# Half of a tile's second product moved ahead of the node's mix on TensorE

### What is the reference?

```python
xn = _layernorm(x)
x = x + gnn(xn, src, dst, edge_weight) + mix(xn)
# gnn: neighbour sum over edges, two products, leaky relu, row norm
# mix: q = softmax(q) * SCALE; out = (q @ context) @ Wout; layernorm * gamma
# ffn, on layernorm(x): for each expert e
h = gelu(einsum('end,edh->enh', xe, W1) + b1)
y = einsum('enh,ehd->end', h, W2) + b2          # the second product
out = (weights[:, :, None] * sel).sum(axis=1)   # top 2 of 8 experts
```

### Which lines change?

The first 24 matmuls of the second product of tile `j - 1` are issued after the last quarter of tile `j`'s first product and ahead of the mix. The other 24 stay at the end of the pass. No instruction is added or removed, and the other engines' programs are the same.

```diff
-        def tile_down(j):
-            for half in range(2):
+        def tile_down(j, halves=(0, 1)):
+            for half in halves:
                 down(j, 0, hhl, banks[5], j + 1, range(half * HC // 2, (half + 1) * HC // 2))
...
             if j is not None:
                 tile_up(j, 3)
+            if j is not None and not_first(j):
+                tile_down(j - 1, (0,))
             node_mix(n)
             if i is not None:
                 edges(i, 2)
                 edges(i, 3)
             if j is not None and not_first(j):
-                tile_down(j - 1)
+                tile_down(j - 1, (1,))
             if e is not None:
                 expert_bias(e)
```

### What does the profiler show before the change?

How to read it: one execution, slowest core, us unless ns; L and a number is a source line. 1 busy time by engine, 2 the same in 40 slices (tenths; PEclk the granted TensorE clock), 3 DMA queues, 4 the chain that set the end, 5 groups by cost and what they waited for, 6 DMA issues and landing times. The chain is left out here.

```text
span 1940.0 us, 43810 instructions
## 1 busy us (share of the span) xinstructions
PE 1468.9 (76%) x13365; PEld 1213.3 (63%) x13365; DVE 1308.7 (67%) x4191; ACT 808.4 (42%) x1694; POOL 1137.4 (59%) x1093
## 2 busy tenths in 40 slices
PE   2459967787799989989898989998998655767620
PEld 1237756566577777777777777877776544655520
DVE  6955557777788888888878888888886583434300
ACT  1424423333455555555555554555555332332310
POOL 0446577777777777777777777777760023343244
PEclk9869966666788899888888888888888877888865
DMA  6654447877676676766777766676764557676643
GB/s 205 219 166 139 131 119 264 276 259 250 189 222 209 212 217 219 220 209 214 221 221 223 222 210 208 215 217 209 214 216 137 175 168 252 213 258 205 171 55 38
DMA packets 186710, 387.40 MB, mean 200 GB/s; under 512 B 28509, under 2 KB 135023, under 8 KB 170271
## 3 DMA queue, kind: packets, MB, share of 16 engines
q1 hardware_dynamic: 128380, 244.76, 39.2%
q0 software_dynamic: 54528, 139.13, 24.9%
q10 hardware_dynamic: 3746, 2.83, 0.5%
HBM read 313.62 MB, written 72.98 MB: 199 GB/s over the span
## 5 line engine op out<-in xcount | busy, mean ns | idle before, releaser
L673 POOL DMA_INDIRECT got<-xn_table,idx x832 | 859.8, 1033 | 368.1 <-issue 231.0
L1588 PE MATMUL bank<-arena,stage 128*128 128x256 f16 x1968 | 284.3, 303 | 0.1
L1588 PEld LDWEIGHTS bank<-arena,stage 128*128 128x128 f16 x1968 | 217.0, 112 | 58.2 <-issue 11.2
L1588 PE MATMUL bank<-hot,got 128*128 128x64 f16 x4992 | 191.5, 199 | 65.5 <-DMA got<-xn_table,idx 59.7
L1588 PEld LDWEIGHTS bank<-hot,got 128*128 128x128 f16 x4992 | 178.4, 102 | 84.5 <-DMA got<-xn_table,idx 70.3
L1588 PE MATMUL bank<-stage,arena 128*128 128x256 f16 x1968 | 223.2, 274 | 5.3 <-DMA stage<-w_table 5.3
L708 POOL DMA_INDIRECT acc<-y_table,dabT x98 | 98.0, 1000 | 194.8 <-DMA out_dram<-acc 137.4
L1588 PEld LDWEIGHTS bank<-stage,arena 128*128 128x128 f16 x1968 | 190.7, 98 | 28.1 <-issue 5.6
L1832 PE MATMUL bank<-ident,arena 128*128 128x128 f32 x224 | 50.7, 368 | 145.4 <-DMA arena<-slots 107.8
L684 POOL DMA_INDIRECT slots<-row,slot x98 | 101.4, 1034 | 95.7 <-DVEq L1338 67.0
L835 ACT ACTIVATE arena<-bank,dabT 128x256 f32<-128x256 f32 x328 | 133.3, 472 | 55.9 <-PE bank L1588 55.4
(11 more groups left out here) (298 smaller groups left out, 3064.9 us busy)
## 6 DMA issues: line engine op xcount, KB each, us to landing
stage<-w_table SPq DMA_DIRECT2D x96, 1024.0 KB, 7.0
stage<-in_L_ffn_W_dram SPq DMA_DIRECT2D x16, 1024.0 KB, 12.0
w_table<-arena SPq DMA_DIRECT2D x16, 1024.0 KB, 5.8
arena<-w_table SPq DMA_DIRECT2D x16, 1024.0 KB, 6.9
arena<-slots SPq DMA_DIRECT2D x56, 260.0 KB, 3.5
got<-xn_table,idx POOLq DMA_INDIRECT x832, 3.1
y_table<-xin SPq DMA_DIRECT2D x41, 256.0 KB
arena<-in_L_ffn_b_dram SPq DMA_DIRECT2D x56, 128.0 KB, 5.8
```

What stands on the lines that cost most here:

```text
L673: pool.indirect_dma_start(out=got[h][:, k, :], out_offset=None, in_=xn16_table[:, :], in_offset=bass.IndirectOffsetOnAxis(ap=idx[h][:, k:k ...
L1588: return pe.matmul(o, lhsT, rhs, start=start, stop=stop, **kw)
```

### What were the times without the change?

| what | value |
| --- | --- |
| time, median of 3 (lowest to highest) | 1940.92 us (1935.58 to 1946.92) |
| profiled execution, time and span | 1941.81 us, 1940.0 us |
| PE busy | 1468.9 us (76%) |
| DVE busy | 1308.7 us (67%) |
| POOL busy | 1137.4 us (59%) |
| ACT busy | 808.4 us (42%) |
| mean granted clock of TensorE | 0.823 of full |

### What was expected?

The prediction took a loop through TensorE and VectorE, not either engine alone, to bound the passes with expert tiles. It summed 1941 + 50 + 15 - 4 = 2002 us, with a range of 1975 to 2024 us.

### Faster or slower?

Slower: a run takes 3.6% more time than it did.

The changed kernel took 2011.55 us (median; 2008.72 to 2012.83) against 1940.57 us for the kernel before in the same set of runs: 71 us more, a ratio of 1.0362 with a 95% interval of 1.0329 to 1.0395. The profiled execution took 2010.3 us with a span of 2008.5 us, at a mean granted clock of 0.824 (0.823 before).

What follows compares the result with a forecast made beforehand.

Steps and rivals of the forecast that it cites:

- The loop, read from who waits for whom: In expert-tile passes: TensorE 15.1 us from transposes to mix, then VectorE 10.4 us to its read, 25.5 us a pass.
- 2.7 us more ahead of the mix: On TensorE ahead of the mix: 24 of the 48 matmuls that took 5.41 us add 2.7 us to the loop.
- 0.6 us back at ScalarE's root: On VectorE: its wait for ScalarE's square root, 0.6 us a pass, ends before the later mix, leaving 2.1 us growth.
- 50 us for 24 passes and 15 us for 15 others: Passes where TensorE waited for the read grow 2.1 us each; the other 15 take half, 1 us each.
- 4 us back from a higher clock: Over the kernel: a busy share that falls may buy some granted clock back, 4 us taken off.
- The strongest way to the other side: Longer slack behind the mix takes in gather waits and slow-clock stretches, clock rises; near 1930 us (faster by over 0.5%: 0.04).

### Why was the prediction right, and where its terms were off?

**The main cause.** The kernel takes 71 us more (1940.57 to 2011.55 us) because the first 24 of the 48 matmuls of an expert tile's second product, 2.7 us a pass, now stand ahead of the mix (the node's linear attention), in the one part of the pass in which TensorE is waited for. A pass is a loop: TensorE leads up to the mix, VectorE takes the mix through two norms, the edge sums and the split to its read of the second product, and the next tile's transposes wait for that read. With the same first half as a piece of its own, but right behind the mix, the kernel took 1941.99 us (ratio 1.0011, interval 0.9996 to 1.0026): not the cut of the product and not ScalarE's earlier release, but the place ahead of the mix costs.

**The loop, read from who waits for whom: right in the main.** The forecast held that neither engine alone is the limit, but a loop through both: 15.1 us of TensorE from the transposes to the mix and 10.4 us of VectorE from there to its read. The kernel before was not quite as regular: its transposes waited for that read in 25 of the 39 passes with a second product, in 7 for the transfer of the expert rows (by 0.2 us in the pass behind the one that was read, where the read had ended 0.25 us earlier) and in 7 for nothing; and TensorE had one gap of 0.26 us on its way to the mix. In the changed kernel VectorE's waits for the mix rose from 53.7 to 151.3 us and TensorE's for VectorE's read from 35.9 to 95.8 us, while all engines became less busy. Two variants bear out the two parts. With the whole product ahead of the mix the kernel took 2142.79 us, 131 us more than with half of it; the other 2.7 us in 39 passes are 105 us of these. And with TensorE's idle time filled with matmuls whose result nobody uses (filler), which held its clock at 1.00, two instructions of VectorE (weighted masks for the edges) moved from behind the mix into its wait for the mix made a pass 0.9 to 1.0 us shorter (1988.15 to 1959.39 us). The Trainium skill, in the page "Perfetto Trace Analysis", section "Optimization Strategies", says to work on the engines that block the critical path when the matmul engine sits idle for them; the moved masks agree with it (29 us less) where the clock was held, and did not show it without filler (2008.87 us, 3 us less than the changed kernel), where the granted clock in the passes fell from 0.87 to 0.81.

**2.7 us more ahead of the mix: right.** TensorE's way from the transposes to the end of the mix went from 15.1 to 17.6 us in the pass read, and on average over the passes from 540 to 1460 us from 14.9 to 17.5 us, 2.6 us more.

**0.6 us back at ScalarE's root: right, and a little more.** The forecast took off VectorE's wait for a square root of ScalarE, which would end before the later mix does. That wait is gone. VectorE's way from the start on the mix to the read of the product went from 9.6 to 9.8 us down to 8.9 us; 0.6 us of it is the root; of the rest, some instructions were shorter, such as the first of the expert gates (0.43 us in some passes before, 0.21 us after), and why is open.

**50 us for 24 passes and 15 us for 15 others: the sum was near, the split was wrong.** I counted 2.1 us for each pass in which TensorE waited for VectorE's read, and took the others as another kind, with half the cost. They are not: the 39 passes grew by 1.81 us on average (70.6 us in all). The 25 in which the transposes had waited for the read grew by 44 us together, 1.8 us each, where I had 50 us for 24; the 14 others by 26 us, 1.9 us each, where I had 15 us for 15. One term too high and one too low partly made up for each other, which is luck.

**4 us back from a higher clock: wrong.** The granted clock in two long stretches of the passes was 0.88 and 0.87 before and is 0.87 and 0.88 now. A less busy TensorE was granted no more: in both kernels the clock falls right behind the idle time ahead of the transposes, and with this idle time filled it stayed at 1.00. These 4 us and the 6 us by which the two kinds of passes together came out higher are the 10 us between the 2002 us predicted and the measured 2011.55 us.

**The strongest way to the other side, that slack and a rising clock take in the delay: did not happen.** Where the clock moved in a variant, it moved down: 0.78 with the whole product ahead, 0.83 with a quarter, 0.81 with the masks moved. With the clock held at 1.00 in the passes of both kernels by such filler, the kernel before took 1920.98 us and the changed one 1988.15 us, 67 us apart, and a pass grew by 1.86 us, against 1.81 us without filler. So no part of the cost can be put down to the clock beyond the noise, some 9 us either way (an estimate from the intervals of the two measurements).

### What carries over to other kernels?

Find the loop that two engines make through each other's waits, and count a moved piece only by whether it lands in the part in which its engine is waited for; the same 24 matmuls cost 71 us ahead of the mix that VectorE waits for (2.7 us in each of 39 passes, less what comes back) and nothing that could be measured right behind it. When a saving on the waiting engine brings nothing, look at the granted clock of the same stretch before the theory is given up: it can take the saving back to the last microsecond. A few matmuls in TensorE's idle time are a cheap way to hold the clock, and so to compare two orders by themselves; one then has to see that the filler itself does not end last.

### What did the hardware show that I had not expected?

- Added work that nobody uses made the kernel before faster: 16 matmuls a pass in TensorE's idle time, 1938 to 1942 us down to 1920.98 us (ratio 0.9876, interval 0.9845 to 0.9908), with the clock in the passes at 1.00 in place of 0.88.
- In the kernels without filler the clock stood at 1.00 while TensorE was mostly idle ahead of the transposes and at 0.50 (1.2 GHz) right behind that, when the work had come back: in the changed kernel 0.35 us of work from 1118.50 to 1120.00 us and 0.07 us up to 1121.50 us, then 0.50 until about 1129 us, and the same again in the next pass. The Trainium skill, "TensorE: Matmul & The Clock Gate", section "Loop structure matters more than you think", puts it that "Whether your matmuls stay warm is determined by your loop nest"; these traces agree, as the fall came back in each pass at the same place of the loop.
- How low the mean clock went hung on where in the pass the fall came, and not on how much TensorE did. With the two masks moved and no filler, TensorE did as many matmuls as in the changed kernel (3752 against 3759 from 650 to 1100 us) at a lower clock (0.81 against 0.87). That it was busy for longer there (394.80 against 382.00 us) is the low clock itself: the four transposes of a tile took 1.11 us in place of 0.65 us. Why the fall comes earlier there, at the transposes and not behind them, is open.
- The low clock cost less than its length says: held away, TensorE's work from the transposes to the mix shrank by 2.3 us, and 1.7 us of that came back as waits for VectorE's router.
